# Two fused attention and expert layers on one core: the sums and reciprocals of the second layer's selection leave VectorE, and the slots are laid out anew

## The chip, the cores and the metric

The kernel runs on one NeuronCore of a Trainium2 chip. The core has TensorE (PE; its weight loads are listed apart as PEld), VectorE (DVE), ScalarE (ACT), GpSimd (POOL) and SyncE (SP, which issues most DMAs here). They run at the same time, each through its own list of instructions in order, and wait for each other by semaphores. The metric is the time of one execution on the device in microseconds, lower is better.

## What is computed

Input are x (16 batch rows of 112 tokens, 256 wide) and a context of 375 keys per batch row. There are two layers, each an attention over the context and an expert block, with gates in front of the sums. The core of the reference, names shortened:

```python
x = x + tanh(g_xattn[0]) * attention(layernorm(x), ctx)       # 16 heads of 16, softmax over 375 keys
x = x + tanh(g_ffn[0])   * moe(layernorm(x))                  # 8 experts 256-1024-256, the top 2 of a token
x = x + tanh(g_xattn[1]) * sparse_attention(layernorm(x), ctx)
x = x + tanh(g_ffn[1])   * small_experts(layernorm(x))        # 16 experts of 64, the top 4 of a token

def sparse_attention(...):
    scores = einsum('bhsd,bhnd->bhsn', Q, K) / SCALE
    topk_scores, topk_indices = top_k(scores, 32)             # 32 of 375
    sparse_weights = softmax(topk_scores)
    context = einsum('bhsk,bhskd->bhsd', sparse_weights, take(V, topk_indices))
```

Everything is float32.

## The kernel before

**Slots.** The 1792 (token, head) rows of a batch row are worked as 14 score tiles of 128 rows by 375 keys, one tile a slot, with `SLOTS = 14` slots per batch row and layer. An even slot and the odd one behind it are a pair. For a pair of the first layer (L0): TensorE computes the scores of both tiles (`sc`, L640), VectorE takes their row maxima (L1110), GpSimd negates and scales these (`negate`, L972, into `negm`), ScalarE takes the exponentials with a running sum into `den` (L826, `exps`), GpSimd raises the sums to the power -1 (L984) and scales the tiles (`scale`, L977). TensorE transposes a scaled tile (`transposes`, L649) `LAG` = 5 slots behind its scores, ScalarE copies it out into `pT` (`copy_pT`, L849), and PV0 and PV1 (`weighted`, L663) multiply the first and the second half of the tiles with the values. The tiles stand in a ring of `RING` = 6 buffers `etile`.

**The second layer (L1)** needs the 32 largest of 375. VectorE takes the eight largest of each tile (L1113, L1114, into `tops`); GpSimd negates the first; ScalarE takes the exponentials of the tile (L829) and of the eight (L831). Then `select` goes four rounds on VectorE: replace the last eight found by zero (L1132, into `rest`), find the next eight (L1140). Of the instructions in a round, one counts the semaphore `chain` on for the next to wait for; 12 such links make a pair. Ahead of the last round VectorE sums the 32 of both tiles into `den` (L1122), and between its two replacements it takes the reciprocals into `rden` (L1131). GpSimd's `keep` then subtracts `rest` from the tile, which leaves the 32 alone (L994), and scales by `rden` (L977). In an odd slot `keep` works for the pair of three slots before.

**Stages.** Around the 14 slots the projections and the rest are issued as named stages. `PLAN` is a table for each layer, slot to stages; `EARLY` stages go ahead of that slot's transposes on TensorE, those of `PLAN` behind them. K0 and K1 make the two halves of the next keys, Q0 and Q1 of the queries (Q0 and K0 one batch row ahead), V01 and V2 the values, O the output product, LN1F, LN2F, XN normalise and transpose for the expert block, GATE and GATE2 the router's logits and choice, RANK counts the tokens per expert (L738, L739), XB adds the gated output bias to x on GpSimd (L1006), LN1Q, LN2Q, XQ normalise for the next row's attention. PICK, KEYS, SEL, HWT, VAL are the small experts of L1.

**Expert tiles and events.** The experts of L0 work on three groups of 6, 6 and 4 batch rows. When a group's attention is done, its tokens are sorted by expert: BASE (first row of each expert), PUT (indirect DMAs on GpSimd's queue that scatter x rows into `tile_rows`, two for each batch row), ROWS (SyncE). Then tiles of 128 tokens run as units: R loads and transposes a tile (L775), U0 and U1 the first matrix (L785), D the second (L792), GpSimd adds the bias (L1012). Behind the last, GET (indirect gathers on GpSimd's queue, L1045, two for each batch row; the first waits for all stored rows) and ADD (VectorE adds them to x). PUT, GET and ADD go in `PUTS = 3` steps for a group, the GETs first and all ADDs behind them.

**The order.** `program()` yields one list of steps: at most one slot of each layer, some expert units and one event. Every engine goes through the same list and issues what of a step is its own. L1's slots go in pairs, as soon as their batch rows have been through ADD (`due_now`); L0's slots and the units fill in by the costs in `TENSOR` and `VECTOR`; `gated()` says when a group's dispatch starts. So one line of `PLAN` moves work on all engines. In the time line this gives: the first layer alone to 233 us, the tiles of group 0 to 441, the return of group 0 to 491, L0 alone again to 551, then L1 beside L0 and tiles, and L1 alone from 1550 to 1802 us.

## Time and profile before

| | |
|---|---|
| runs of the kernel before | 1848.25, 1849.94, 1855.5 us (median 1849.94) |
| the profiled execution | 1852.09 us, of it 1850.3 us span |
| busy, TensorE | 1437.3 us (78%) |
| busy, VectorE | 1206.0 us (65%) |
| busy, ScalarE | 881.2 us (48%) |
| busy, GpSimd | 902.0 us (49%) |
| chain that ended last, by engine | PE 33%, DVE 31%, POOL 13%, issue 10%, ACT 7% |

The shares are means over the whole span. The page also gives each engine's busy tenths in 40 slices; from slice 35 on VectorE is at 9 and TensorE at 6 to 7, from slice 7 to 10 it is the other way round. So each stage has its own limit, and rows are to be read by stage. Times in them are us from the span's start.

### The profile page before, as it was taken

How to read it: one execution, taken by the hardware profiler on the slowest of the kernel's cores; microseconds unless marked ns; L12 is line 12 of the kernel's file. 1: busy time of each engine (PE TensorE's matmuls, PEld its weight loads, DVE VectorE, ACT ScalarE, POOL GpSimd, SP SyncE). 2: the span in 40 equal slices, each digit the busy share in tenths (PEclk: the TensorE clock that was granted, in tenths of full speed). 3: DMA queues.
4: the chain of work that ended last, by engine and by line, in shares of the span. 5: the costliest groups of instructions: out<-in, count | busy, mean ns of one | idle time of the engine just before them, and what ended most of it. 6: DMA issues, size and time to landing. Idle time of an engine off the chain costs nothing.

```text
span 1850.3 us, 30740 instructions
## 1 busy us (share of the span) xinstructions
PE 1437.3 (78%) x9750; PEld 1048.4 (57%) x9750; DVE 1206.0 (65%) x3809; ACT 881.2 (48%) x2662; POOL 902.0 (49%) x1320
## 2 busy tenths in 40 slices
PE   5888869997788678898889467765899876657665
PEld 3656558885554446676666345533677664434443
DVE  2333321002435975578889588999876899999994
ACT  4676734443675435545545254532545443334431
POOL 4666651224664664444445555545444455444442
PEclk9898979998888769999999788876999996877687
DMA  6000047872000303453342100004265410000000
GB/s 208 10 18 10 18 148 267 274 263 93 20 15 9 120 30 120 137 195 117 128 153 68 50 1 12 3 9 134 86 225 182 152 61 6 12 11 3 9 3 5
DMA packets 56932, 156.61 MB, mean 85 GB/s; under 512 B 14946, under 2 KB 36052, under 8 KB 43604
## 3 DMA queue, kind: packets, MB, share of 16 engines
q1 hardware_dynamic: 53700, 147.30, 24.0%
q0 software_dynamic: 3072, 7.34, 1.3%
q8 instruction: 80, 1.31, 0.3%
q14 instruction: 80, 0.66, 0.1%
HBM read 140.20 MB, written 14.42 MB: 84 GB/s over the span
## 4 chain that ended last, share of the span: by engine, by line
PE 33%; DVE 31%; POOL 13%; issue 10%; ACT 7%; POOLq 4%; DVEq 2%; DMA 1%; ACTq 0%
DVE rest L1132 14%; PE mb L785 10%; PE mb L792 8%; DVE tops L1140 8%; POOL etile L977 6%; PE sc L640 5%; POOL rden L984 3%; PE tb L649 2%; DVE tops L1113 2%; POOLq L985 2%; PE mb L766 2%; PE mb L693 2%; DVE tops L1114 2%; POOL w L1045 1%; PE mb L746 1%
## 5 line engine op out<-in xcount | busy, mean ns | idle before, releaser
L994 POOL TENSOR_TENSOR etile<-etile,rest 128x375 f32<-128x375 f32 x224 | 215.1, 982 | 347.4 <-DVE rest L1132 346.5
L977 POOL TENSOR_TENSOR etile<-etile,rden 128x375 f32<-128x375 f32 x448 | 356.0, 816 | 40.4 <-issue 11.8
L1132 DVE MATCH_REPLACE8 rest<-tops,rest 128x375 f32<-128x375 f32 x672 | 354.6, 532 | 0.8 <-issue 0.8
L649 PE MATMUL tb<-ident,etile 128*125 128x128 f32 x1344 | 271.3, 325 | 99.0 <-POOL etile L977 95.8
L649 PEld LDWEIGHTS tb<-ident,etile 128*125 128x125 f32 x1344 | 212.1, 215 | 222.3 <-issue 202.2
L1140 DVE MAX8 tops<-rest 128x8 f32<-128x375 f32 x672 | 332.8, 536 | 0.0
L849 ACT ACTIVATE pT<-tb 125x384 f32<-125x384 f32 x448 | 217.0, 500 | 187.5 <-PE tb L649 185.9
L1110 DVE TENSOR_REDUCE top<-sc 128x2 f32<-128x750 f32 x112 | 104.5, 934 | 256.5 <-PE sc L640 256.1
L785 PE MATMUL mb<-xT,w 128*128 128x128 f32 x1600 | 197.1, 283 | 18.9 <-DVE X L1185 10.7
L785 PEld LDWEIGHTS mb<-xT,w 128*128 128x128 f32 x1600 | 193.0, 199 | 25.2 <-DVE X L1185 11.9
L829 ACT ACTIVATE etile<-sc,negm 128x375 f32<-128x375 f32 x224 | 128.8, 575 | 158.1 <-POOL negm L972 158.0
L792 PE MATMUL mb<-w,hT 128*128 128x256 f32 x800 | 187.7, 389 | 20.8 <-ACT qt L898 11.3
L792 PEld LDWEIGHTS mb<-w,hT 128*128 128x128 f32 x800 | 152.0, 194 | 44.9 <-ACT qt L898 12.9
L919 ACT ACTIVATE hT<-mb,b 128x128 f32<-128x128 f32 x400 | 114.4, 369 | 121.8 <-PE mb L785 121.5
L640 PE MATMUL sc<-kT,qs 32*128 32x375 f32 x512 | 135.0, 618 | 40.9 <-ACT etile L826 18.7
L826 ACT ACTIVATE etile<-sc,negm 128x375 f32<-128x375 f32 x224 | 127.8, 586 | 70.9 <-POOL negm L972 70.7
L640 PE MATMUL sc<-kT,qt 64*128 64x375 f32 (+1 forms) x384 | 131.2, 593 | 33.3 <-ACT etile L829 29.6
L1113 DVE MAX8 tops<-sc 128x8 f32<-128x375 f32 x112 | 61.4, 548 | 142.0 <-PE sc L640 141.4
L1012 POOL TENSOR_TENSOR yrow<-yrow,b 128x256 f32<-128x256 f32 x50 | 36.4, 729 | 195.2 <-ACT yrow L925 195.2
L693 PE MATMUL mb<-ctxT,wk 128*128 128x375 f32 x256 | 118.7, 596 | 9.1 <-DVE lrow L1190 3.6
L1132 DVE MATCH_REPLACE8 rest<-tops,etile 128x375 f32<-128x375 f32 x224 | 117.6, 532 | 0.0
L663 PE MATMUL mb<-pT,vz 125*32 125x112 f32 x3072 | 93.9, 275 | 24.0 <-ACT pT L849 22.6
(173 smaller groups left out, 2100.0 us busy)
## 6 DMA issues: line engine op xcount, KB each, us to landing
w<-in_w SPq DMA_DIRECT2D x100, 1024.0 KB, 5.0
ctxT<-in_ctxT SPq DMA_DIRECT2D x32, 375.0 KB, 3.0
b<-in_b SPq DMA_DIRECT2D x50, 128.0 KB, 4.3
xrow<-tile_rows SPq DMA_DIRECT2D x50, 128.0 KB, 4.4
tile_out<-yrow SPq DMA_DIRECT2D x50, 128.0 KB, 5.0
tile_rows<-w SPq DMA_DIRECT2D x3, 768.0 KB, 13.4
out_x<-out_row SPq DMA_DIRECT2D x16, 112.0 KB, 1.9
X<-in_x SPq DMA_DIRECT2D x1, 1680.0 KB, 10.5
```

The lines of the kernel that those rows point to most:

```text
L640: pe.matmul(sc[banks_of(layer, serial(step, layer))[0]][:, i, 0:KEYS], who, kT[layer][rows, c, :], start=True, stop=True)\
L649: mm = pe.transpose(tb[k][0:KCH, t * P:(t + 1) * P], etile[layer][g % RING][:, t * KCH:(t + 1) * KCH], ident[:])
L693: mm = pe.matmul(m[:, 0:KEYS], w[layer, "k"][:, c, oc * P:(oc + 1) * P], ctxT[layer][:, c, :], start=(c == 0), stop=(c == DC - 1))
L785: mm = pe.matmul(m[:, i * TILE:(i + 1) * TILE], w1[arg % 2][:, c, at:at + P], xT[:, c, :], start=(c == 0), stop=(c == DC - 1))
L792: mm = pe.matmul(m[:, 0:D], hT[:, i, :], w2[arg % 2][:, i, :], start=(i == 0), stop=(i == FT - 1))
L826: act.activation(e[:], src[:, s % 2, 0:KEYS], ACT.Exp, bias=bias_s, scale=SCALE, accum_out=den[0][:, s:s + 1]).then_inc(s_used[0], 1)
L829: act.activation(e[:], src[:, s % 2, 0:KEYS], ACT.Exp, bias=bias_s, scale=SCALE)\
L849: act.activation(dst, src, ACT.Copy).then_inc(t_copied[k], 1)
L977: pool.tensor_tensor(e[:], e[:], rden[layer][:, s:s + 1].broadcast_to([P, KEYS]), ALU.mult)\
L994: pool.tensor_tensor(e[:], e[:], rest[(g + i) % RESTS][:], ALU.subtract)
L1132: ins = dve.match_replace(z[:], top[:, 8 * r:8 * r + 8], z[:] if r else e[:], 0.0)
L1140: linked(dve.max(tops[:, s + i, 8 * r + 8:8 * r + 16], rest[(g + i) % RESTS][:]))
```

## The change

**Selection.** VectorE's sum and reciprocal go. ScalarE gets `total`: in an even slot, for the pair of four slots before, it waits for the pair's 12 links and copies the 32 of each tile with an accumulated sum (two activations of 128x32). GpSimd's `keep` is split: `only`, the two subtracts, stays in the odd slot, three behind; the new `keep` in the even slot, four behind, waits for ScalarE's sums, raises them to the power -1, and scales. In `select` the waits for links are set to match.

**Slots.** `LAG` goes from 5 to 6 and `RING` from 6 to 7, PV1 and PV0 one slot later, and both tables of `PLAN` are written anew. RANK of a batch row goes out of its slot 13 into slot 2 of the row behind it, and a group's dispatch waits for that slot.

**Events.** PUT, GET and ADD go one batch row (two DMAs) a step, the ADD of a row two steps behind its GET, and fewer steps stand between ROWS and the first unit (`REST_R` 6 to 3).

```diff
-LAG = 5
-RING = 6
+LAG = 6
+RING = 7
 RESTS = 4
...
-EARLY = {5: ("PV1",), 12: ("PV0",)}
+EARLY = {6: ("PV1",), 13: ("PV0",)}
+RANKED, NORMED = 2, 8
 PLAN = (
-    {0: ("Q1",), 1: ("K1",), 2: ("XB",), 4: ("LN1Q",), 5: ("LN2Q",), 6: ("O", "V01"), 7: ("LN1F", "V2", "XQ"),
-     8: ("LN2F",), 9: ("XN",), 10: ("GATE",), 11: ("K0",), 12: ("GATE2", "Q0"), 13: ("RANK", "BO", "BOX")},
-    {0: ("Q1", "HWT0"), 1: ("HWT1", "K1"), 2: ("XB", "VAL"), 6: ("O", "V01"), 7: ("LN1F", "V2"), 8: ("LN2F",),
-     9: ("XN", "LN1Q"), 10: ("KEYS0", "SEL", "LN2Q"), 11: ("KEYS1", "K0", "XQ"), 12: ("PICK", "Q0"),
-     13: ("BO", "BOX")},
+    {0: ("XB", "Q1"), RANKED: ("K1","RANK",), 4: ("LN1Q",), 5: ("LN2Q",), 7: ("O", "V01","LN1F"), 8: ("LN2F", "XQ"),
+     9: ("V2",), 10: ("XN","Q0"), 11: ("GATE",), 12: ("K0",), 13: ("GATE2", "BO", "BOX")},
+    {0: ("Q1", "HWT0"), 1: ("HWT1", "K1"), 2: ("XB", "VAL"), 7: ("O", "V01"), 8: ("LN1F", "V2"), 9: ("LN2F",),
+     10: ("XN", "LN1Q"), 11: ("KEYS0", "SEL", "LN2Q"), 12: ("KEYS1", "K0", "XQ"), 13: ("PICK", "Q0", "BO", "BOX")},
 )
 
-PREP_SLOTS = ((4, 5, 7, 11, 12, 13), (9, 10, 11, 12, 13))
+PREP_SLOTS = ((4, 5, 8, 9, 10, 12, 13), (10, 11, 12, 13))
-PUTS = 3
-REST_B, REST_R, REST_A = 1, 6, 0
+REST_B, REST_R = 1, 3
...
+        if stage == "RANK":
+            return n >= 2
...
-        return not self.slots or self.slots[0] > (FIRST[self.g + 1], SLOTS - 1)
+        return not self.slots or self.slots[0] > (FIRST[self.g + 1] + 1, RANKED)
...
-            self.waiting = [("GET", (self.g, i)) for i in range(PUTS)] + [None] * REST_A \
-                + [("ADD", (self.g, i)) for i in range(PUTS)]
+            size = SIZES[self.g]
+            self.waiting = [(stage, (self.g, i - ago)) for i in range(size + 2) for stage, ago in (("GET", 0), ("ADD", 2))
+                            if 0 <= i - ago < size]
...
+            def total(g):
+
+                act.wait_ge(chain, due(chain, LINKS))
+                for s in (g % SLOTS, g % SLOTS + 1):
+                    act.activation(spent[:, s, :], tops[:, s, :], ACT.Copy, accum_out=den[1][:, s:s + 1])\
+                        .then_inc(den_ready, 1)
...
+                if step.even(1) and (step.tiles(1) if step.slot(1) > 2 else step.finish(1)):
+                    total(serial(step, 1, 4))
...
             def keep(g):
 
+                s = g % SLOTS
+                pool.wait_ge(den_ready, due(den_ready, 2))
+                pool.tensor_tensor(rden[1][:, s:s + 2], den[1][:, s:s + 2], neg_one[:], ALU.pow)
+                pool.drain()
+                for i in range(2):
+                    scale(1, g + i)
+
+            def only(g):
+
                 for i in range(2):
                     pool.wait_ge(rest_ready, due(rest_ready))
                     e = etile[1][(g + i) % RING]
                     pool.tensor_tensor(e[:], e[:], rest[(g + i) % RESTS][:], ALU.subtract)
-                pool.drain()
-                for i in range(2):
-                    scale(1, g + i)
...
                 if step.odd(1) and (step.tiles(1) if step.slot(1) > 1 else step.finish(1)):
-                    keep(serial(step, 1, 3))
+                    only(serial(step, 1, 3))
+                if step.even(1) and (step.tiles(1) if step.slot(1) > 2 else step.finish(1)):
+                    keep(serial(step, 1, 4))
...
                 for r in rounds:
-                    if r == 3:
-                        dve.wait_ge(chain, links[0])
-                        dve.tensor_reduce(den[1][:, s:s + 2], tops[:, s:s + 2, :], AX.X, ALU.add)
                     for i in range(2):
                         e, z, top = etile[1][(g + i) % RING], rest[(g + i) % RESTS], tops[:, s + i, :]
                         if r == 0:
                             dve.wait_ge(exp_ready, due(exp_ready))
-                        elif r < 3:
-                            dve.wait_ge(chain, links[0] - 1)
-                        if r == 3 and i == 1:
-                            dve.drain()
-                            dve.reciprocal(rden[1][:, s:s + 2], den[1][:, s:s + 2])
+                        else:
+                            dve.wait_ge(chain, links[0] - 1 if r < 3 or i == 0 else links[0])
```

How the order moves, in three places. First TensorE in a batch row while the first layer runs alone, near the row's end, before:

```order
L640 MATMUL sc<-kT,qt 128x375 x2
L663 MATMUL mb<-pT,vz 32x112 x24
L649 MATMUL tb<-ident,etile_1 125x128 x3
L715 MATMUL mb<-xqT,wq 128x112 x2
L649 MATMUL tb<-ident,etile_2 125x128 x3
L738 MATMUL mb<-mask,before 112x8
L739 MATMUL mb<-count,ones_row 112x8
L738 MATMUL mb<-mask,ones_col 1x8
L739 MATMUL mb<-count,ones_row 1x8
L640 MATMUL sc<-kT,qs 128x375 x2
```

and now (`mask,before` and `count` are RANK, `pT,vz` is PV0, `ctxT,wk` K0 or K1, `xqT,wq` Q1):

```order
L695 MATMUL mb<-ctxT,wk 128x375 x2
L663 MATMUL mb<-pT,vz 32x112 x24
L649 MATMUL tb<-ident,etile_0 125x128 x3
L640 MATMUL sc<-kT,qs 128x375 x2
L649 MATMUL tb<-ident,etile_1 125x128 x3
L717 MATMUL mb<-xqT,wq 128x112 x2
L649 MATMUL tb<-ident,etile_2 125x128 x3
L640 MATMUL sc<-kT,qs 128x375 x2
L649 MATMUL tb<-ident,etile_3 125x128 x3
L695 MATMUL mb<-ctxT,wk 128x375 x2
L740 MATMUL mb<-mask,before 112x8
L741 MATMUL mb<-count,ones_row 112x8
```

PV0 stood behind the scores of the pair and now stands behind K0; RANK stood behind the transpose at the row's end and now stands three slots into the row behind, with two scores and K1 in between.

Second, GpSimd in one pair where the second layer runs alone, before (L972 is the negation, L994 the subtract, L977 the scaling):

```order
L972 TENSOR_SCALAR negm<-tops 128x2
L994 TENSOR_TENSOR etile_4<-etile_4,rest 128x375
L994 TENSOR_TENSOR etile_5<-etile_5,rest 128x375
L977 TENSOR_TENSOR etile_4<-etile_4,rden 128x375
L977 TENSOR_TENSOR etile_5<-etile_5,rden 128x375
L972 TENSOR_SCALAR negm<-tops 128x2
```

and now (L983 the negation, L1014 the subtract, L1004 the power, L988 the scaling):

```order
L1014 TENSOR_TENSOR etile_5<-etile_5,rest 128x375
L1014 TENSOR_TENSOR etile_6<-etile_6,rest 128x375
L983 TENSOR_SCALAR negm<-tops 128x2
L1004 TENSOR_TENSOR rden<-den,neg_one 128x2
L988 TENSOR_TENSOR etile_5<-etile_5,rden 128x375
L988 TENSOR_TENSOR etile_6<-etile_6,rden 128x375
```

The negation of the next pair went from behind the subtracts and scalings to between them, and the power is new.

Third, GpSimd where the gathers of group 0 stand beside a batch row of the first layer, before:

```order
L1012 TENSOR_TENSOR yrow<-yrow,b_1 128x256
L1045 DMA w_1<-tile_out,row_of 112x256 x8
L972 TENSOR_SCALAR negm<-top 128x2
L984 TENSOR_TENSOR rden<-den,neg_one 128x2
L977 TENSOR_TENSOR etile_4<-etile_4,rden 128x375
L977 TENSOR_TENSOR etile_5<-etile_5,rden 128x375
L1045 DMA w_1<-tile_out,row_of 112x256 x4
L972 TENSOR_SCALAR negm<-top 128x2
L984 TENSOR_TENSOR rden<-den,neg_one 128x2
L977 TENSOR_TENSOR etile_0<-etile_0,rden 128x375
L977 TENSOR_TENSOR etile_1<-etile_1,rden 128x375
L1006 TENSOR_TENSOR X<-X,bog 112x256
```

and now (L1062 is the gather, L995 the first layer's power, L1023 XB):

```order
L1029 TENSOR_TENSOR yrow<-yrow,b_1 128x256
L1062 DMA w_1<-tile_out,row_of 112x256 x4
L983 TENSOR_SCALAR negm<-top 128x2
L995 TENSOR_TENSOR rden<-den,neg_one 128x2
L988 TENSOR_TENSOR etile_5<-etile_5,rden 128x375
L988 TENSOR_TENSOR etile_6<-etile_6,rden 128x375
L1023 TENSOR_TENSOR X<-X,bog 112x256
L1062 DMA w_1<-tile_out,row_of 112x256 x2
L983 TENSOR_SCALAR negm<-top 128x2
L995 TENSOR_TENSOR rden<-den,neg_one 128x2
L988 TENSOR_TENSOR etile_0<-etile_0,rden 128x375
L988 TENSOR_TENSOR etile_1<-etile_1,rden 128x375
L1062 DMA w_1<-tile_out,row_of 112x256 x2
```

The twelve gathers stood in bunches of eight and four in this piece, and now stand as four, two, two and so on, each behind a pair's negation and weights.

## Rows read from the trace of the kernel before

**Rows 1.** Windows, L0 alone: us, busy (x count) per engine, PE clock, DMA share, GB/s

```profile
47.60:79.70 32.10, 28.88 (x216) 19.64 (x216) 11.15 (x29) 21.37 (x67) 19.63 (x33) 0.85 0.05 13
171.80:199.80 28.00, 24.06 (x215) 16.59 (x216) 11.21 (x30) 20.93 (x66) 19.64 (x33) 1.00 0.05 15
199.80:233.20 33.40, 29.51 (x225) 20.24 (x226) 13.23 (x41) 22.75 (x71) 19.70 (x33) 0.87 0.04 12
440.80:491.50 50.70, 29.69 (x231) 20.04 (x230) 19.20 (x45) 23.15 (x72) 33.19 (x46) 0.79 0.13 38
491.50:523.40 31.90, 28.64 (x215) 19.58 (x216) 11.56 (x29) 20.91 (x66) 19.73 (x33) 0.85 0.05 13
```

(The engines of a window stand in the order PE, PEld, DVE, ACT, POOL.)

**Rows 2.** Windows with the second layer, same columns

```profile
690.00:820.00 130.00, 116.52 (x811) 91.80 (x811) 79.05 (x259) 65.76 (x206) 54.56 (x79) 0.95 0.42 135
1310.00:1500.00 190.00, 171.78 (x1220) 141.05 (x1213) 146.48 (x480) 97.14 (x298) 83.17 (x112) 0.99 0.50 165
1550.00:1802.00 252.00, 169.94 (x958) 106.72 (x950) 244.03 (x804) 100.01 (x274) 119.77 (x163) 0.75 0.02 7
```

**Rows 3.** Line groups, PE, 47.6 to 233.2 us: busy, mean ns, idle before and its enders

```profile
L663 PE MATMUL mb<-pT,vz 125*32 125x112 f32 x576 | 16.9, 267 | 6.5 <-ACT pT L849 6.5
L707 PE MATMUL mb<-ident,xn0F 112*128 112x112 f32 x12 | 2.3, 273 | 5.5 <-DVE xn0F L1156 5.5
L738 PE MATMUL mb<-mask,before 112*112 112x8 f32 x12 | 2.0, 238 | 8.4 <-issue 7.1 <-DVE mask L1211 1.3
```

**Rows 4.** Windows around a fall of the granted clock, columns as in rows 1

```profile
132.30:139.10 6.80, 5.40 (x77) 3.89 (x78) 2.67 (x11) 4.78 (x15) 2.47 (x4) 1.00 0.00 1
139.10:142.50 3.40, 3.40 (x13) 2.62 (x12) 0.71 (x1) 2.69 (x8) 2.46 (x4) 0.50 0.00 0
```

**Rows 5.** Line groups by form, DVE, whole span

```profile
L1122 DVE TENSOR_REDUCE den<-tops 128x2 f32<-128x64 f32 x112 | 24.6, 220 | 3.9
L1131 DVE RECIPROCAL rden<-den 128x2 f32<-128x2 f32 x112 | 18.6, 166 | 10.2
```

**Rows 6.** Line L1113 (first maxima of an L1 pair): what ended DVE's idle time

```profile
  PE sc L640: 141.4, 43
```

**Rows 7.** Time line of one L1 pair alone: start, us, instruction, idle before

```profile
1641.09 1.91 POOL L994 TENSOR_TENSOR etile<-etile,rest 128x375 f32<-128x375 f32 x2 [4.37 <-DVE rest L1132]
1641.69 0.55 DVE L1113 MAX8 tops<-sc 128x8 f32<-128x375 f32 x1
1643.14 1.58 POOL L977 TENSOR_TENSOR etile<-etile,rden 128x375 f32<-128x375 f32 x2
1644.69 0.22 POOL L972 TENSOR_SCALAR negm<-tops 128x2 f32<-128x2 f32 x1
1646.31 2.84 PE L640 MATMUL sc<-kT,qt 128*128 128x375 f32 x4 [1.49 <-ACT etile L829]
1649.95 0.55 DVE L1113 MAX8 tops<-sc 128x8 f32<-128x375 f32 x1
```

**Rows 8.** Time line around the events of group 0: PUT's end, GETs, a wait

```profile
266.65 0.66 PE L775 MATMUL mb<-ident,xrow 128*128 128x128 f32 x2 [4.26 <-DMA xrow<-tile_rows]
...
445.56 1.07 POOL L1045 DMA_INDIRECT w<-tile_out,row_of  x1 [3.53 <-DMA tile_out<-yrow]
446.94 0.94 POOL L1045 DMA_INDIRECT w<-tile_out,row_of  x1 [0.30 <-issue]
...
458.95 0.97 PE L649 MATMUL tb<-ident,etile 128*125 128x128 f32 x3 [12.43 <-POOL etile L977]
```

**Rows 9.** Line groups by form, whole span: prices of the new operations' neighbours

```profile
L984 POOL TENSOR_TENSOR rden<-den,neg_one 128x2 f32<-128x2 f32 x112 | 81.1, 724 | 0.0
L831 ACT ACTIVATE tops<-tops,negm 128x8 f32<-128x8 f32 x224 | 68.0, 303 | 0.0
L826 ACT ACTIVATION_READ_ACCUMULATOR etile<-sc,negm 128x1 f32 x224 | 48.7, 217 | 0.0
L640 PE MATMUL sc<-kT,qt 64*128 64x375 f32 (+1 forms) x384 | 131.2, 593 | 33.3 <-ACT etile L829 29.6
```

More of the change, by code:

```diff
@@ L137, in todo @@
                     if self.has(layer, stage):
-                        out.append((layer, stage, n))
+                        out.append((layer, stage, n - 1 if stage == "RANK" else n))
         if not early:
@@ L160, in expert_units @@
         yield [("D", t)]
-def part_of(g, part):
-    first = [FIRST[g] + SIZES[g] * i // PUTS for i in range(PUTS + 1)]
-    return range(first[part], first[part + 1])
 def slots_of(layer):
@@ L461, in build @@
         exp_ready = sem("exp_ready")
+        den_ready = sem("den_ready")
         chain = sem("chain")
@@ L686, in run @@
                 if stage in ("PV0", "PV1"):
-                    weighted(layer, int(stage[2]), m, k)
+                    last = arg * SLOTS + 6 if stage == "PV0" else arg * SLOTS - 1
+                    weighted(layer, int(stage[2]), m, k, last)
                 if stage in ("K0", "K1"):
```

26 lines of the change are left out of this document (14 added, 12 removed).

## The prediction

> **What bounds the kernel now.** I read the profile by stage, since the busy shares of the whole span mix three regimes. First the windows of the first layer while it runs alone [rows 1]: of a batch row of 28.0 us at the full granted clock TensorE is busy 24.06 us, ScalarE 20.93, GpSimd 19.64, VectorE 11.21. So TensorE bounds it, and about 3.9 us per batch row are waits. Six such rows, from 47.6 to 233.2 us, take 185.6 us, 30.9 each and not 28.0: the granted clock of the first one shown and of the last is 0.85 and 0.87, that of the one with 28.0 is 1.00. Then the windows of the second layer [rows 2]: from 1550 to 1802 us, where it is alone, VectorE is busy 244.03 of 252.00 us and bounds the stage; from 1310 to 1500 us, beside expert tiles, TensorE is busy 90%, and from 690 to 820 us too. So time off VectorE is worth something in the pairs of the first kind only. The view of the line that starts a pair's selection tells how many those are [rows 6]: in 43 of 112 pairs VectorE sat idle before that line, for TensorE's scores, 141.4 us in all. In 69 it did not.
>
> **First layer alone: where TensorE waits.** The groups of TensorE between 47.6 and 233.2 us [rows 3] name three waits of some size: 6.5 us before the weighted values (the pT copy), 5.5 before the transpose of xn0F, 8.4 before the rank counts (the mask). The change moves the producer further ahead in all three. PV1 goes from slot 5, where nothing but a transpose stands behind the copy, to slot 6, behind two score matmuls; XN stands two slots behind LN2F instead of one, with V2 between; RANK goes three slots behind GATE2, with PV0, two scores and K1 between. Each now has over 2 us of matmuls ahead of it, against waits of about 1 us for each row (20.4 over six rows and three places), so I take all 20.4 us as covered. New exposure: PV0 moves from behind scores to behind K0, and with TensorE faster the third and fifth transposes of a row come up to ScalarE, which after the new Q1, exponentials and K1 is about as far along as TensorE. I allow 0.6 us per row, 3.6 in six. Net: **-16.8 us**.
>
> **The clock there.** The granted clock falls behind those waits: from 132.3 to 139.1 us TensorE was busy 5.40 of 6.80 us, and from 139.1 the clock was 0.50, the 1.2 GHz level, with TensorE busy throughout [rows 4]. Over six rows the half level costs 185.6 - 6 x 28.0 = 17.6 us. With the three waits gone I expect most but not all of it back, two thirds: **-11.7 us** (ends 0 and 17.6). The Trainium skill, "TensorE: Matmul & The Clock Gate", Part 1, says that the throttled level is the default and sustained activity releases it; by that rule alone all 17.6 would come back, and the sum would be 5.9 lower. That activity precedes a return to the full level is not what this row shows; it shows the fall.
>
> Batch rows 10 and 11 have the same waits [rows 1]: 2 x 2.8 = -5.6, and two thirds of 31.90 - 28.00 = -2.6 for the clock. Pieces of rows 7 and 12 that run alone have a rank and a PV1 wait each that go: -2. Together **-10.2 us**.
>
> **The events.** GpSimd's queue carries the scatters (PUT) and gathers (GET), 1.24 us each (0.94 and 0.30 to the next issue [rows 8]). Twelve gathers in three bunches now stand between negations and weights of the first layer, and TensorE waits 12.43 us behind one bunch of eight [rows 8]. The stretch from 440.8 to 491.5 us takes 50.7 us for a batch row of 28.0 [rows 1]. After, the gathers go out two at a time, one issue step in two. GpSimd's own work sets the floor: 12 x 1.24 + 19.7 [rows 1] + 3.5 for the stored rows [rows 8] = 38.1 us, so at best 50.7 - 38.1 = 12.6 us; I take **-10** (ends 0 and 12.6; nothing lost, since no DMA is added). For the first PUT, GpSimd issues the same twelve and SyncE's ROWS waits for all of them as before; BASE comes three slots later in TensorE's work, and less first-layer work of GpSimd stands between the twelve. TensorE starts the tiles at 266.65 [rows 8], 33.4 us after the last batch row in front of them (233.2); with the twelve scatters and a smaller share of GpSimd's own row it would be some 30: **-3**. Group 1 should gain a little in the same way (L1 goes on after the first ADD, with three gathers ahead of it and not six), group 2 lose, since two steps without any slot stand in VectorE's order ahead of an ADD and wait for a landing: 0 together, ends -10 and +10.
>
> **VectorE's selection.** Removed per pair are the reduction (220 ns), the reciprocal (166 ns) and the two idle stretches in front of them, 3.9 and 10.2 us over 112 [rows 5]: (24.6 + 18.6 + 3.9 + 10.2) / 112 = 0.51 us. Nothing is added on VectorE. In the 69 pairs that do not wait this is worth 35.3 us; in the 43 others it only lengthens the wait, so the ends are 35.3 and 57.3, or 0 if another engine comes up at once (a rival). **-35.3 us**.
>
> **What ScalarE and GpSimd get.** ScalarE: two activations with an accumulator per pair. The 128x32 form is not in this trace; between the 128x8 activation with 303 ns and accumulator reads of 217 ns [rows 9], twice, 1.0 us is the upper end, some 0.8 with overlap the lower. GpSimd: the power of 128x2, 724 ns, and a drain, 0.14 as between subtract and scale (1643.00 to 1643.14 [rows 7]): 0.87. Both engines are 40 to 48% busy where VectorE is full [rows 2], so the 100 us on each are hidden there; what would uncover them is order, not sum. ScalarE's wait for the 12 links of a pair stands at the head of an even slot. Behind it wait that slot's pT copies and evacuations, behind those the next exponentials. But VectorE ends those 12 links ahead of the pair's last two replacements, and those ahead of the next pair's maxima, and the next exponentials cannot start before these. GpSimd's loop gets shorter: in the alone stretch the subtracts of a pair (1.91 us) and both scales (1.58) stand ahead of the negation of the next pair, which starts at 1644.69, 3.0 us after the first of its maxima begins (1641.69); the scores that hang on it end at 1649.15, 0.80 us before VectorE takes them at 1649.95 [rows 7], 8.26 us after the maxima of the pair ahead. Now only the subtracts stand ahead, the power and scales come after. That gives the loop 1.58 us, against 0.51 that it loses. Scales are needed half a slot later too (the sixth slot, not the fifth). In the pairs where TensorE waits for second-layer exponentials, 29.6 us before those scores [rows 9], part of the wait goes: a quarter, **-7 us** (ends 0 and 29.6). In the tail one more power and one accumulator read stand in the last chain, minus one reduction and reciprocal: **+1**.
>
> **Sum.** -16.8 - 11.7 - 10.2 - 10 - 3 - 35.3 - 7 + 1 = -93.0. The profiled execution took 1852.1 us (span 1850.3), 0.1% over the median of the three runs, within them; 1852.1 - 93.0 = **1759 us**.
>
> The Trainium skill, "GPSIMD Engine Reference", section 4.1, speaks against one part: elementwise work belongs on VectorE, GpSimd being about half as fast. The trace agrees and is harsher: 724 ns against 166 for the two reciprocals. If time followed the engine's price, 112 x 0.558 = 62.5 us would be added and the 35.3 not gained: 1857 us. That hangs on GpSimd being in the loop, which is the slower rival below.
>
> **Rivals.** (1) The first layer does not speed up: ScalarE, 21 of 28 us busy there, becomes the next wait, and the clock goes on falling. For it: ScalarE's order is fixed and 85% full at 25 us per row. Against: its waits for TensorE, now some 7 us per row, close up too. It loses 16.8 + 11.7 + 10.2: 1798 us. Chance 0.14. (2) In the 69 pairs the scores come just 0.51 us later for VectorE, as the loop on ScalarE's new wait closes: 35.3 and 7 are lost, 1801 us. For it: the 0.80 us of slack above. Chance 0.10. (3) The events stall more than before, as ADDs in VectorE's order wait for gathers behind GpSimd's now longer queue; three groups at 15 us each: about 1804. Chance 0.04. (4) **Slower**: both additions come into the pair's loop and the earlier negation does not help. The loop is now 8.26 - 0.80 = 7.46 us; with 0.87 and 1.0 it is 9.3, so a pair takes 1.06 us more than now in 69 pairs: +73, and -35.3 and -7 are lost: 1759 + 42 + 73 = 1874. It decides from the point where the negation's 1.58 us are taken up by ScalarE's wait. Chance 0.06. (5) Gains and losses cancel (rivals 1 and 2 together): 1840, chance 0.04. That leaves 0.62 for the forecast.
>
> **How the numbers follow.** About 0.5% (9 us) is what a measurement here can tell from no change. Faster by more: 0.62 + 0.14 + 0.10 + 0.04 = 0.90; same 0.04; slower 0.06. The lower end takes all 57.3 instead of 35.3, the rest of the clock and half of what the negation could give more: 1759 - 37 = 1722. The upper end, 1808, holds rivals 1 to 3.
>
> **What would show it.** VectorE's pairs in the last alone stretch at 7.75 us and not 8.26; negation of a pair about 1.5 us after the first of its maxima begins and not 3.0, before the scales; first-layer rows at 25 to 26.5 us with granted clock above 0.95, no wait of over 0.7 us before the rank counts, xn0F or the weighted values; the row after the tiles of group 0 at about 40 us. Wrong: new idle time of VectorE before its first maximum of a pair in the last stretch, ended by TensorE behind ScalarE's accumulating activations, or rows of the first layer still near 28 us.

## The result and the profile after

The changed kernel takes 1807.14 us (median of 4 runs, 1802.41 to 1808.67) against 1849.1 before: a ratio of 0.976, 95% interval 0.973 to 0.979. That is 42 us gained, where 93 were forecast. The profiled execution took 1808.5 us, span 1806.8.

By stage first. Windows of the trace after, then of before where the stage isn't in [rows 1, 2]; columns as in [rows 1].

```profile
48.10:205.00 156.90, 146.61 (x1283) 99.37 (x1284) 64.69 (x172) 125.47 (x397) 117.64 (x198) 1.00 0.05 16
205.00:247.10 42.10, 17.06 (x119) 11.62 (x118) 13.05 (x43) 11.73 (x36) 26.46 (x37) 0.66 0.44 146
420.80:471.90 51.10, 36.71 (x278) 24.92 (x278) 19.09 (x48) 23.82 (x75) 33.12 (x46) 0.73 0.13 38
471.90:524.10 52.20, 48.77 (x430) 33.10 (x429) 21.49 (x59) 41.72 (x133) 39.23 (x66) 1.00 0.06 16
1262.80:1481.30 218.50, 189.82 (x1294) 154.39 (x1294) 156.61 (x489) 109.92 (x385) 99.64 (x135) 0.95 0.43 144
1524.20:1758.57 234.37, 162.77 (x880) 104.03 (x880) 228.27 (x712) 105.31 (x364) 133.15 (x183) 0.72 0.03 8
```

```profile
47.60:233.20 185.60, 162.69 (x1296) 110.83 (x1296) 69.90 (x186) 128.98 (x401) 118.03 (x198) 0.90 0.05 14
233.20:266.60 33.40, 18.93 (x109) 12.82 (x107) 8.81 (x27) 10.97 (x35) 23.33 (x32) 0.76 0.52 185
491.50:551.40 59.90, 52.71 (x429) 36.16 (x430) 22.76 (x58) 42.07 (x132) 39.36 (x66) 0.92 0.05 14
1311.40:1509.60 198.20, 177.96 (x1239) 146.31 (x1238) 152.59 (x503) 101.13 (x311) 85.44 (x116) 0.99 0.48 159
1560.70:1802.05 241.35, 162.87 (x922) 101.97 (x922) 233.95 (x765) 93.29 (x255) 113.76 (x157) 0.75 0.03 8
```

Read in pairs: six rows of the first layer alone went from 185.60 to 156.90 us, at clock 1.00; rows 10 and 11 from 59.90 to 52.20. From row 7's first maxima to the first tile it takes 42.10 us and not 33.40. The return of group 0 is unchanged (51.1 us from the last tile's last product to row 10, before from 440.4 to 491.5). Group 2's tiles take 218.50 and not 198.20. The last stretch went from 241.35 to 234.37.

In the last stretch a plain pair is as forecast. Its time line after (start, us, instruction, idle before):

```profile
1663.99 1.91 POOL L1014 TENSOR_TENSOR etile<-etile,rest 128x375 f32<-128x375 f32 x2 [3.62 <-DVE rest L1145]
1664.35 0.55 DVE L1132 MAX8 tops<-sc 128x8 f32<-128x375 f32 x1
1665.87 0.22 POOL L983 TENSOR_SCALAR negm<-tops 128x2 f32<-128x2 f32 x1
1666.92 1.58 POOL L988 TENSOR_TENSOR etile<-etile,rden 128x375 f32<-128x375 f32 x2
1667.49 2.84 PE L640 MATMUL sc<-kT,qt 128*128 128x375 f32 x4 [5.62 <-ACT etile L831]
1671.19 0.23 ACT L840 ACTIVATE spent<-tops 128x32 f32<-128x32 f32 x1 [3.27 <-DVE tops L1153]
1672.10 0.54 DVE L1132 MAX8 tops<-sc 128x8 f32<-128x375 f32 x1
```

The negation begins 1.5 us after the first maximum (before 3.0 [rows 7]), the scores end at 1670.33, 1.77 us before VectorE takes them, and a pair is 7.75 us and not 8.26. Yet a batch row of seven pairs there takes 61.3 to 61.8 us now and took 62.8 to 63.8 before: 1.3 to 2.3 us less, where seven times 0.51 is 3.6. And VectorE's wait for scores, over the whole span, is not smaller than it was, 149.5 us in 45 pairs (before 141.4 in 43 [rows 6]):

```profile
  PE sc L640: 149.5, 45
```

So the plain pairs did what was forecast, and something else in the new layout gave half of it back.

### The profile page after: what moved, and what is told of

Its sections match the earlier page's. It is cut to its first block, busy times and chain, and to the rows that moved or that the text cites. A ratio compares the mean times of both kernels' runs of the same rounds, so it can differ in the third digit from the quotient of the medians.

```text
span 1806.8 us, 30969 instructions
## 1 busy us (share of the span) xinstructions
PE 1423.9 (79%) x9750; PEld 1043.9 (58%) x9750; DVE 1177.8 (65%) x3585; ACT 929.3 (51%) x3110; POOL 979.4 (54%) x1432
## 4 chain that ended last, share of the span: by engine, by line
PE 38%; DVE 31%; POOL 11%; issue 7%; ACT 6%; POOLq 3%; DVEq 2%; DMA 1%; ACTq 0%
DVE rest L1145 14%; PE mb L787 10%; PE mb L794 10%; DVE tops L1153 8%; POOL etile L988 5%; PE sc L640 5%; PE tb L649 3%; ACT hT L928 2%; PE mb L701 2%; PE mb L695 2%; DVE tops L1132 2%; POOL rden L995 2%; DVE tops L1133 2%; POOLq L996 2%; PE mb L748 1%
## 5 line engine op out<-in xcount | busy, mean ns | idle before, releaser
L988 POOL TENSOR_TENSOR etile<-etile,rden 128x375 f32<-128x375 f32 x448 | 354.7, 813 | 49.2 <-issue 21.5
L1014 POOL TENSOR_TENSOR etile<-etile,rest 128x375 f32<-128x375 f32 x224 | 216.1, 986 | 226.9 <-DVE rest L1145 226.7
L649 PEld LDWEIGHTS tb<-ident,etile 128*125 128x125 f32 x1344 | 204.7, 213 | 149.9 <-issue 120.6
L649 PE MATMUL tb<-ident,etile 128*125 128x128 f32 x1344 | 266.4, 322 | 22.6 <-ACT pT L858 19.0
L640 PE MATMUL sc<-kT,qs 32*128 32x375 f32 x512 | 129.4, 600 | 70.9 <-ACT etile L831 27.4
L640 PE MATMUL sc<-kT,qt 64*128 64x375 f32 (+1 forms) x384 | 128.2, 590 | 59.0 <-ACT etile L831 54.7
L1132 DVE MAX8 tops<-sc 128x8 f32<-128x375 f32 x112 | 61.7, 551 | 151.1 <-PE sc L640 149.5
L701 PE MATMUL mb<-wv,ctxT 128*125 128x256 f32 x384 | 104.1, 411 | 17.7 <-DVE X L1198 15.9
L840 ACT ACTIVATE spent<-tops 128x32 f32<-128x32 f32 x224 | 50.0, 230 | 126.4 <-DVE tops L1153 126.2
```

Of the source, the lines that this page charges most:

```text
L640: pe.matmul(sc[banks_of(layer, serial(step, layer))[0]][:, i, 0:KEYS], who, kT[layer][rows, c, :], start=True, stop=True)\
L649: mm = pe.transpose(tb[k][0:KCH, t * P:(t + 1) * P], etile[layer][g % RING][:, t * KCH:(t + 1) * KCH], ident[:])
L701: mm = pe.matmul(m[0:KCH, (t % 2) * D:(t % 2 + 1) * D], ctxT[layer][:, c, t * KCH:(t + 1) * KCH], w[layer, "v"][:, c, :], start=(c == 0), ...
L988: pool.tensor_tensor(e[:], e[:], rden[layer][:, s:s + 1].broadcast_to([P, KEYS]), ALU.mult)\
L1014: pool.tensor_tensor(e[:], e[:], rest[(g + i) % RESTS][:], ALU.subtract)
```

## The experiments

Medians of four or more runs; the ratio to the kernel before, with its 95% interval, is in the last column. The kernel before was run again with each batch of experiments, with medians of 1849.1 to 1853.1 us, so a difference of a few us between batches is not evidence. A mixed step is one with a slot of each layer. In same slots an even slot of one layer stands beside an even one of the other, in opposite slots beside an odd one. A tile of group 2 is said to stand in the slot of the second layer in whose step its U0 and U1 are issued.

| run | us | ratio |
|---|---|---|
| selection alone, old layout | 1852.99 | 1.001 (0.998 to 1.004) |
| change without the selection | 1833.51 | 0.990 (0.986 to 0.993) |
| change, group 2's tiles in odd slots | 1799.44 | 0.971 (0.967 to 0.974) |
| change with the old events | 1783.94 | 0.962 (0.959 to 0.966) |
| change, opposite slots throughout | 1779.01 | 0.961 (0.957 to 0.964) |
| change, same slots throughout | 1823.03 | 0.983 (0.979 to 0.987) |
| before, opposite slots | 1854.78 | 1.001 (0.999 to 1.004) |
| change, transposes five slots behind | 1881.7 | 1.015 (1.011 to 1.019) |
| opposite, RANK in slot 0 | 1776.52 | 0.961 (0.958 to 0.965) |
| opposite, events in bunches | 1781.64 | 0.964 (0.960 to 0.967) |
| opposite, without the selection | 1814.5 | 0.982 (0.979 to 0.986) |
| opposite, sums at the slot's end | 1801.81 | 0.976 (0.972 to 0.980) |
| change, old second-layer table | 1764.82 | 0.953 (0.950 to 0.956) |
| opposite, old second-layer table | 1738.82 | 0.938 (0.935 to 0.941) |
| change, only normalisations moved back | 1785.64 | 0.964 (0.960 to 0.968) |
| the fastest, with an early scatter | 1740.4 | 0.939 (0.936 to 0.943) |

**Selection alone.** `total`, `keep`, `only` and `select` as changed, in the kernel before.

> The kernel before, with the new selection alone (sums on ScalarE, reciprocals on GpSimd, subtracts ahead of the next negation); slots, tables and events stay as before. Theory 1 (the selection gains, the new layout of the second layer loses it again): 30 to 45 us faster than before, about 1810, with pairs in the last stretch at 7.8 us. Theory 2 (ScalarE's new wait at the head of an even slot, or GpSimd's longer queue, eats the gain): within 15 us of before, 1835 to 1850, and TensorE's waits for exponentials grow.

It gained nothing over the whole, though rows of the last stretch got shorter (60.8 to 61.3 us, before 62.8 to 63.8). The transposes' wait for GpSimd's scalings, whole span, of this run, of before and of the change:

```profile
L653 PE MATMUL tb<-ident,etile 128*125 128x128 f32 x1344 | 274.0, 328 | 184.3 <-POOL etile L990 182.0 <-ACT pT L860 2.2
```

```profile
L649 PE MATMUL tb<-ident,etile 128*125 128x128 f32 x1344 | 271.3, 325 | 99.0 <-POOL etile L977 95.8 <-ACT pT L849 2.9
```

```profile
L649 PE MATMUL tb<-ident,etile 128*125 128x128 f32 x1344 | 266.4, 322 | 22.6 <-ACT pT L858 19.0 <-POOL etile L988 3.6
```

With scalings half a slot later and transposes still five slots behind, the wait went from 95.8 to 182.0 us; in the change, with the sixth slot, it is 3.6.

**The change without the selection.** The old `keep` and `select` in the changed kernel, `total` and `only` out.

> The changed kernel with the selection as it was (sum and reciprocal on VectorE, subtracts and scalings together in the odd slot), slots, tables and events stay new. If the selection is worth what was forecast (35 us and 7), it is 1845 to 1850; if it is worth only what the last stretch shows (1.5 us per batch row alone, some 25 us in all), 1830; if the new layout leaves it nothing, 1805 to 1810.

26.4 us slower than the change: the selection is worth something only with the sixth slot, and then less than the 42 forecast.

**Transposes five slots behind** in the changed kernel.

```diff
-LAG = 6
-RING = 7
+LAG = 5
+RING = 6
...
-EARLY = {6: ("PV1",), 13: ("PV0",)}
+EARLY = {5: ("PV1",), 12: ("PV0",)}
```

> The changed kernel with transposes five slots behind again (ring of six, PV1 at slot 5, PV0 at 12), all else as changed. If the new selection needs the sixth slot (as the run of the selection alone, which gained nothing, suggests), TensorE waits for GpSimd's scalings again, in the mixed stretches above all, and the first layer's PV1 for its copy: 1825 to 1840. If the tables alone carry the gain: 1805 to 1812.

74.6 us slower than the change, and slower than before. The transposes wait 167.0 us for scalings again:

```profile
L649 PE MATMUL tb<-ident,etile 128*125 128x128 f32 x1344 | 276.2, 329 | 169.4 <-POOL etile L988 167.0 <-ACT pT L858 2.3
```

Even the first layer alone needs the sixth slot: its rows took 30.5 us and not 26.1, and PV1 and PV0 waited 21.3 us for their copies in six rows (before 6.5 [rows 3]; line groups of TensorE, 49.1 to 232.1 us):

```profile
L663 PE MATMUL mb<-pT,vz 125*32 125x112 f32 x576 | 23.2, 328 | 21.3 <-ACT pT L858 21.3
```

The transpose of xn0F and RANK had no wait in this run, so their moves hold, but without the sixth slot a row is only 0.4 us shorter than the 30.9 of before. The sixth slot with the old tables was not run.

**Group 2's tiles in odd slots.** One more empty step ahead of them.

```diff
-REST_B, REST_R = 1, 3
+REST_B, REST_R = 1, (3, 3, 4)
...
-                + [("ROWS", self.g)] + [None] * REST_R
+                + [("ROWS", self.g)] + [None] * REST_R[self.g]
```

> The changed kernel with one more empty step ahead of the tiles of group 2 alone, so that the first matrix of a tile falls into odd slots of the second layer again (11 of 14) and not into even ones (14 of 14). Theory A (the tiles' phase against the pairs' scores costs the 15 us that batch rows 9 to 12 of the second layer lose against before): these rows go from 255 us to about 240 and the whole to about 1793. Theory B (the loss is ScalarE's and GpSimd's longer lists, whatever the phase): within 4 us of 1807.

Rows 9 to 11 of the second layer went from 255.0 to 246.1 us, 9 of the expected 15. TensorE issues a pair's scores at the head of the even slot's step, so U0 and U1 of an odd slot stand right ahead of the next scores, and those of an even slot behind the pair's own. VectorE's wait for scores over these rows fell from 59.6 to 44.6 us, and its wait for gathered rows grew from 7.5 to 11.5.

**The old events** (`part_of`, `PUTS = 3`, GETs ahead of ADDs).

> The changed kernel with scatters, gathers and additions in three bunches for a group as before, all gathers ahead of the additions; the later start of a dispatch and the shorter rest stay. If the interleaving is what makes the dispatch of group 0 9 us longer, its time from batch row 7 to the first tile goes from 42 to about 36 us. If the return of group 0 gains nothing from the interleaving, batch row 9 stays at 47 to 51 us. If the interleaving does what was forecast, batch row 9 gets 8 to 10 us longer. The whole: 1800 to 1815, as the phase of the tiles changes too.

23 us faster than the change, but not where expected: the dispatch of group 0 stayed at 41.7 us and row 9 at 47.0. The gain was in rows 5 to 7 of the second layer (258.5 to 235.5 us). In this run the first layer's pairs stand in the odd slots of the second layer's in all mixed steps; in the change only in the first 17 of 47. That gave the theory of the next three runs, that this phase of the two layers is what counts.

**Opposite and same slots.** `REST_R` of (3, 4, 3) as above turns the second mixed stretch; for "same" an empty slot in `PREP_SLOTS` of the second layer, beside it, turns the first; in the kernel before, `HOLD = 11, 13` (for `12, 0`) lets the second layer start one step earlier.

> The changed kernel with one more empty step ahead of the tiles of group 1 alone. With it the first layer's pairs stand in the odd slots of the second layer's in all 45 mixed steps (in the changed kernel only in the first 17 of 47), and 12 of 14 tiles of group 2 begin in odd slots. Scatters, gathers and additions stay interleaved. Theory A (the phase of the two layers, not the bunching, is what made the run with the old events faster): batch rows 5 to 7 of the second layer take some 20 us less than in the changed kernel, rows 9 to 11 some 8 less: about 1780. Theory B (bunches of gathers are better than single rows): 1797 to 1803, as only group 2's tiles gain.

> The changed kernel with the first layer's pairs in the same slots as the second layer's in all 46 mixed steps, as in the kernel before (an empty slot ahead of the second layer's first row, and an empty step in group 1's dispatch). Theory A: the 15 us that batch row 0 of the second layer gained against before (88.8 to 73.6) are lost, and some of row 1's: 1822 to 1835. If the gain there comes from the selection and the sixth slot, it stays at 1805 to 1812.

> The kernel before, unchanged but for the second layer's first batch row, which starts one step earlier; so the two layers' pairs stand in opposite slots in all 49 mixed steps, and 13 of 14 tiles of group 2 begin in even slots (before: 12 in odd). Theory A: rows 0 and 1 of the second layer gain about 15 us, rows 5 to 7 some 10 to 20, group 2's tiles lose about 8: 1820 to 1835. If opposite slots help only with transposes six slots behind, 1845 to 1860.

1779, 1823 and 1855: the two phases, of the layers and of group 2's tiles, which turn with it, move the changed kernel by 44 us. The trace of the change alone shows the layers' part, as it has both phases: from the first maximum of a second-layer pair to that of the next, beside a pair of the first layer and with no tile or event, it takes 9.43 us in opposite slots (5 such pairs) and 11.77 in same ones (6).

The total of 1779 is as expected, the place is not. Rows 5 to 7 took 258.6 us in opposite slots and 258.5 in the change; rows 0 to 4 went from 404.3 to 394.2 and rows 9 to 11 from 255.0 to 231.1. But the last are not the same work: three of group 2's 14 tiles run ahead of row 9 in that run (352 matmuls of U0 and U1 in these rows and not 448).

For the kernel before, no change in the whole does not mean that the phase is nothing there. Such a pair went from 12.08 us (13) to 10.96 (12), and row 0 from 88.9 to 79.2, but group 2's tiles went into even slots, and rows 9 to 11 from 240.0 to 252.8. The run does not separate the two; the transposes' wait for scalings stayed at 94.8 us.

Row 0 of the second layer beside the first, with pairs in the same slots, then in opposite ones (the change): windows of the two, then VectorE's line group of the first maxima in each.

```profile
543.80:629.10 85.30, 65.71 (x347) 39.72 (x347) 65.59 (x205) 42.89 (x146) 45.50 (x71) 0.66 0.20 62
```

```profile
537.90:611.50 73.60, 57.35 (x388) 37.03 (x392) 65.10 (x205) 46.38 (x154) 45.57 (x71) 0.83 0.19 61
```

```profile
L1132 DVE MAX8 tops<-sc 128x8 f32<-128x375 f32 x8 | 4.4, 551 | 12.8 <-PE sc L640 12.8
```

```profile
L1132 DVE MAX8 tops<-sc 128x8 f32<-128x375 f32 x8 | 4.4, 549 | 4.1 <-PE sc L640 4.1
```

VectorE's busy time is the same (65.6 and 65.1 us). In the same slots the scores of both layers are issued together, VectorE waits 12.8 us for the second layer's, and the granted clock is 0.66; in opposite slots 4.1 us and 0.83. Whether the lower clock is a cause of the longer row or follows from its waits was not separated.

**Three more on the opposite version.** RANK in slot 0 (`{0: ("XB", "Q1", "RANK"), 2: ("K1",)`), scatters and gathers in bunches (with `REST_R` set so that the phases stay), and the old selection.

> As the run with opposite slots throughout (1779), but RANK in slot 0 of the row behind it and not in slot 2, so that every dispatch starts two slots earlier (one more empty step keeps group 2's tiles in odd slots). If the later start is what makes the dispatch of group 0 9 us longer than before, its time from batch row 7 to the first tile goes from 43 to about 37 us; rows of the first layer alone stay at 26.1, or get up to 1 us longer, since TensorE comes to RANK sooner behind GATE2. If the dispatch is longer for its single scatters, it stays at 43. The whole: 1770 to 1785.

> Opposite slots throughout and odd slots for 11 of 14 tiles of group 2, as in the run with 1779, but scatters, gathers and additions in three bunches for a group as before. If bunching or not is nothing to the time, within 6 us of 1779; if the interleaving gains as forecast (10 us in the return of group 0 and something in the others), 1785 to 1795.

> Opposite slots throughout (the run with 1779) with the selection as before on VectorE. If the selection is worth 2 to 3 us for each batch row of the second layer that VectorE bounds, as the first such pair of runs gave (26 us), 1800 to 1808. If more of the kernel is bound by VectorE now and it comes near the forecast 42, 1815 to 1821.

The first scatter came 3.6 us earlier in the row, the first tile no earlier (43.1 us after row 7 began): a miss. Bunches or single rows are the same to 2.6 us, so bunching had no part in the gain of the old events. The selection is worth 35.5 us here.

**Sums at the end of the slot's list.** The call of `total` behind the last stages of the step.

> Opposite slots throughout (the run with 1779), with ScalarE's two sums of a pair at the end of their slot's list, behind the copies of transposes and all else of that slot, and not at its head. If ScalarE's wait at the head holds up what hangs on it, 5 to 15 us faster: 1764 to 1774. If the wait is over before anything behind it is due, within 4 us of 1779; if GpSimd's power and scalings now come late for the transposes, slower by 5 or more.

22.8 us slower. GpSimd's power waits for the sums in the same slot, and with them the negations behind it; line groups of GpSimd in this run, then in the one with 1779:

```profile
L1004 POOL TENSOR_TENSOR rden<-den,neg_one 128x2 f32<-128x2 f32 x112 | 81.0, 723 | 260.8 <-ACT spent L840 260.4
```

```profile
L1004 POOL TENSOR_TENSOR rden<-den,neg_one 128x2 f32<-128x2 f32 x112 | 81.2, 725 | 0.0
```

So of the two places the head of the list is the better one.

**The old second-layer table** from slot 7 on (but for V2, which stays in 8), in the change (phases kept by `HOLD = 11, 13`) and in the opposite version.

```diff
-    {0: ("Q1", "HWT0"), 1: ("HWT1", "K1"), 2: ("XB", "VAL"), 7: ("O", "V01"), 8: ("LN1F", "V2"), 9: ("LN2F",),
-     10: ("XN", "LN1Q"), 11: ("KEYS0", "SEL", "LN2Q"), 12: ("KEYS1", "K0", "XQ"), 13: ("PICK", "Q0", "BO", "BOX")},
+    {0: ("Q1", "HWT0"), 1: ("HWT1", "K1"), 2: ("XB", "VAL"), 7: ("O", "V01", "LN1F"), 8: ("LN2F", "V2"),
+     9: ("XN", "LN1Q"), 10: ("KEYS0", "SEL", "LN2Q"), 11: ("KEYS1", "K0", "XQ"), 12: ("PICK", "Q0"),
+     13: ("BO", "BOX")},
```

> The changed kernel with the second layer's stages behind slot 7 one slot earlier, where the kernel before had them (normalisations in slots 8 and 10 and not 9 and 11, router choice in 12 and not 13); its first row starts so that the phases of the two layers and of the tiles stay as in the changed kernel (17 mixed steps opposite, 30 in the same slots, 13 of 14 tiles of group 2 in even slots). Theory C (VectorE's normalisations and sigmoids run twice to four times as long in odd slots, beside GpSimd's subtractions: 1.3 us for each batch row): xn1Q and xn1F at 0.40 us, rows of the last stretch at 60.2 to 60.8 us and not 61.3 to 61.8, the whole 1790 to 1800. If those operations are slow beside any work of GpSimd, which has some in even slots too now: 0.6 us and more each, within 5 us of 1807.

> The same table of the second layer with opposite slots throughout (all 47 mixed steps) and 10 of 14 tiles of group 2 in odd slots. If theory C and the phases are independent, 10 to 15 us under the 1779 of the run with opposite slots: 1764 to 1770, and the fastest kernel of the study. If the stages in even slots collide with the other layer's scores there, 1775 to 1790.

1764.8 and 1738.8: 42 and 40 us gained, where 7 to 17 and 10 to 15 were expected, and the second is the fastest of the study. In the first, rows of the last stretch take 59.2 to 59.9 us, 3.7 less than before in the mean; so the 3.6 of the selection are all there once the table is the old one. Line groups by form of VectorE in the last stretch, of the change (1524.2 to 1708.8 us), then of the first of these runs (1484.4 to 1662.9), three batch rows each:

```profile
L1169 DVE TENSOR_SCALAR xn1Q<-X,mv1Q,rstd1Q 112x256 f32<-112x256 f32 x3 | 2.3, 777 | 0.0
L1169 DVE TENSOR_SCALAR xn1F<-X,mv1F,rstd1F 112x256 f32<-112x256 f32 x3 | 2.3, 771 | 0.0
L1233 DVE TENSOR_SCALAR sexp<-sexp 112x16 f32<-112x16 f32 x3 | 2.0, 653 | 0.0
```

```profile
L1170 DVE TENSOR_SCALAR xn1F<-X,mv1F,rstd1F 112x256 f32<-112x256 f32 x3 | 1.2, 398 | 0.0
L1170 DVE TENSOR_SCALAR xn1Q<-X,mv1Q,rstd1Q 112x256 f32<-112x256 f32 x3 | 1.2, 397 | 0.0
L1234 DVE TENSOR_SCALAR sexp<-sexp 112x16 f32<-112x16 f32 x3 | 0.5, 159 | 0.0
```

In odd slots, where GpSimd's subtracts run, three operations take 2.20 us per batch row and not 0.95. In the whole trace of the change 26 of the second layer's 32 normalisations overlap a GpSimd subtract of a tile and take 765 to 1143 ns; the other six, alone or beside GpSimd's small operations and DMA issues, take 402 to 428. Of the 26, the 25 that overlap subtracts alone each end 147 to 151 ns after the end of the subtract that was running when they began. By the Trainium skill, "SBUF — State Buffer", section "SBUF: two separate sides", VectorE and GpSimd share a pair of ports as an exclusive lock, which a VectorE operation in a two-port mode or with two inputs in SBUF, or a GpSimd operation, holds for its whole instruction while the other waits. The trace agrees in that these operations end only behind the subtract; no row shows in which mode they run.

**Only the normalisations moved back** (LN1F in 7, LN2F 8, LN1Q 9, LN2Q 10; the rest from slot 10 on as changed).

> The changed kernel with only the second layer's normalisations one slot earlier, in even slots (LN1F 7, LN2F 8, LN1Q 9, LN2Q 10); XN, the keys, the selection of experts and PICK stay in 10 to 13 as in the changed kernel, and so do all phases (17 opposite, 30 in the same slots, 14 tiles of group 2 in even slots). xn1 should be back at 0.40 us, sexp stay at 0.65. If slow normalisations are what the table costs, most of the 42 us that the run with the whole table gained: 1770 to 1785. If the later keys, PICK and the waits for hid are it, 1792 to 1802.

21.5 of the 42 us. The other 20.8 come with XN, KEYS, SEL, PICK and the next row's K0, XQ and Q0 back in their old places. VectorE's longer operations account for a part of each. The normalisations of the second layer take 22.9 us in the change, 14.3 in this run and 14.7 with the whole old table (13.6 before): 8.6 of the 21.5. `sexp`, `pdrop` and `selw` of the router's choice take 21.8, 22.3 and 13.2 us in the same three: 9.1 of the 20.8. The 26 of these that took over 260 ns in the change each ended 24 to 36 ns behind a subtract of GpSimd; one `pdrop` of 112x4, with two subtracts beside it, took 2052 ns where 170 is usual. The rest of the 42 is not attributed. The transposes' wait for the weighted hidden values grew in the change, and PICK, which now stands in slot 13 one slot ahead of HWT0, looks like the reason (before, the change, the old table in the change, and this run):

```profile
L761 PE MATMUL mb<-ident,hid 112*128 112x112 f32 x128 | 23.9, 326 | 12.9 <-POOL hid L1023 12.9
```

```profile
L763 PE MATMUL mb<-ident,hid 112*128 112x112 f32 x128 | 26.4, 352 | 48.6 <-POOL hid L1040 45.1 <-ACT hT L928 3.4
```

```profile
L764 PE MATMUL mb<-ident,hid 112*128 112x112 f32 x128 | 25.5, 341 | 46.7 <-POOL hid L1041 36.1 <-ACT qt L908 7.2 <-ACT hT L929 3.4
```

```profile
L764 PE MATMUL mb<-ident,hid 112*128 112x112 f32 x128 | 24.8, 334 | 39.1 <-POOL hid L1041 34.3 <-ACT hT L929 3.4 <-ACT qt L908 1.3
```

But this run, with PICK still in slot 13, has 34.3 us of it, no more than the 36.1 with PICK in 12. So PICK's place is not what lengthened that wait, and the wait explains none of the 20.8.

**An early scatter** in the fastest version: one `indirect_dma_start` of zeros into `tile_out` on GpSimd at the program's start.

> The fastest version so far (1739), with one more scatter on GpSimd's queue at the program's start (zeros into rows of a scratch tensor that are all written again before they are read), so that the first scatter of group 0 isn't the first of the program. If the 5.6 us that GpSimd's drain stands behind that scatter is a cost of the first one alone, it goes to about 0.9, and the time from batch row 7 to the first tile from 42 to about 37 us; the whole 1733 to 1737. If the drain waits for the scatter's own transfers under the load of that moment, nothing changes.

Nothing changed: the drain behind the first scatters of group 0, which GpSimd's program has between the power and the scalings, took 5.99 us again. In the change (time line of GpSimd, then windows):

```profile
219.29 0.95 POOL L1052 DMA_INDIRECT tile_rows<-kept,row_of  x1 [0.30 <-issue]
...
226.85 1.58 POOL L988 TENSOR_TENSOR etile<-etile,rden 128x375 f32<-128x375 f32 x2 [5.61 <-issue]
```

```profile
215.00:222.00 7.00, 7.00 (x70) 4.98 (x69) 4.70 (x18) 2.89 (x10) 5.36 (x8) 0.75 0.96 304
222.00:228.00 6.00, 1.59 (x10) 0.84 (x9) 0.94 (x1) 1.47 (x5) 1.15 (x2) 0.77 1.01 389
```

The DMA engines were full (share 0.96 to 1.01), mostly with the first tiles' weights, when the scatter went out, and GpSimd stood still until 226.85. With the old events the same drain, behind four scatters, took 5.28 us at a share of 1.02. In the kernel before, the first such drain came behind eight scatters, at 255.25 us with a share of 0.42 in the 7 us ahead of it, and took 1.10. That fits the load as the cause, but it was not tried by itself.

## Why the prediction was wrong

Two steps failed: the events, forecast at -13 and measured at +8.7 us, and the second layer's table, which had no term and cost 42. The phases of the two layers and of group 2's tiles, which were not seen, turned part of it either way. That the stated range reaches to 1808 is owed to rivals 1 to 3, none of which came: that 1807 lies in it is luck.

- **First layer alone** (forecast -16.8 and -11.7, together -28.5): measured -28.7. That the sum held is luck, as two errors cancel: TensorE's idle time fell from 22.9 to 10.3 us (window minus busy), by 12.6 and not 16.8, and its busy time by 16.1 and not 11.7, as the clock came back whole and not by two thirds. Rows 10 and 11: -7.7 measured, -8.2 forecast with their clock. PV1 and PV0 still wait 7.0 us for copies in six rows, 1.2 a row, which was taken as covered, with 0.7 as the most (line group of TensorE, 48.1 to 205 us):

```profile
L663 PE MATMUL mb<-pT,vz 125*32 125x112 f32 x576 | 16.3, 261 | 7.0 <-ACT pT L858 7.0
```

  All this needs the sixth slot, as the run with five shows; what the sixth slot would give with the old tables is open.
- **The events** (-10 and -3): 0.0 and +8.7. This step failed. The floor of 38.1 us added GpSimd's gathers and its own work, but a scaling behind a fresh gather waits 0.90 to 1.04 us and not 0.14 (in the trace before, 1.22 and 1.04), and TensorE's wait of 12.43 us behind one bunch came back as 3.3, 3.6, 2.5 and 4.0 us behind several, with the clock at 0.73 (before 0.79). At the dispatch the first scatter goes out 12.8 us into the row and not 10.1, and the scatters take 24.5 us from the first to the last and not 18.7, 5.6 of it the one drain. TensorE is idle 25.0 of the 42.1 us, where it was 14.5 of 33.4, most of it in one wait for the first tile's rows (4.26 before [rows 8]):

```profile
247.07 0.66 PE L777 MATMUL mb<-ident,xrow 128*128 128x128 f32 x2 [23.48 <-DMA xrow<-tile_rows]
```

  Bunches alone and an earlier start alone do not bring it back (41.7 and 43.1 us to the first tile).
- **VectorE's selection** (-35.3) and **the earlier negation** (-7): 26.4 measured in the change for both together, 35.5 in opposite slots. The price per pair was right (0.51). The negation came as early as forecast, but the wait that it was to shorten, 29.6 us before those scores [rows 9], is 54.7 in the change (whole span):

```profile
L640 PE MATMUL sc<-kT,qt 64*128 64x375 f32 (+1 forms) x384 | 128.2, 590 | 59.0 <-ACT etile L831 54.7 <-ACT etile L828 4.4
```

  TensorE no longer waits 95.8 us at the transposes, and waits here instead for part of that; with five slots it was 4.4 here and 167.0 there. So no gain of the negation by itself is shown. The tail's +1 was -0.1 (48.3 us from the last maxima to the end before, 48.2 after).
- **What was costed at nothing.** The second layer's table, where the normalisations and what stands behind them go one slot later, had no term. It is the largest error: 42 us lost. Half of it came back with the normalisations alone, and 17.7 us in all are VectorE operations that take longer beside GpSimd's tile-wide ones (8.6 and 9.1 us); the other 25 us are not attributed.
- **What was not seen.** The new order puts the first mixed stretch into opposite slots: 16 us gained (1807.1 against 1823.0 with the same slots throughout). Group 2's tiles fell into even slots: 8 us lost (1807.1 against 1799.4 in odd ones).
- **The sum.** 51 us are missing from the forecast: 42 (table) + 21.7 (events) + 8 (group 2's phase) - 16 (first stretch) = 55.7. This leaves out the selection, 26.4 and not 42.3; with its 15.9 it would be 71.6, some 20 us more than the 51. The runs are not additive (the selection is worth 26.4 or 35.5 by the phase), so this is no closed account. The lower end of the range adds up to 39 (22.0 + 5.9 + 11.3) and not 37; nothing hangs on that.
- **The rivals.** Rivals 1 to 3 gave 1798, 1801 and 1804, near the measurement, and none was it. Rival 1: the first layer did speed up. Rival 2: in the last stretch scores end 1.77 us ahead of VectorE, not late. Rival 3: the events did stall, but not through additions that wait for gathers; that wait of VectorE fell from 22.9 to 12.4 us (whole span, before and after):

```profile
L1254 DVE SCALAR_TENSOR_TENSOR X<-w,w_of,X 112x256 f32<-112x256 f32 x32 | 21.0, 692 | 23.6 <-DMA w<-tile_out,row_of 22.9
```

```profile
L1267 DVE SCALAR_TENSOR_TENSOR X<-w,w_of,X 112x256 f32<-112x256 f32 x32 | 22.2, 695 | 13.8 <-DMA w<-tile_out,row_of 12.4
```

  Rival 4's loop through ScalarE and GpSimd showed only where ScalarE's sums come late, in the run with the sums at the slot's end.

## What to carry to other kernels

When a change re-times a whole table, each engine's new neighbours are terms of the sum too: here moving stages by one slot cost 42 us, more than the 26 to 36 that the new operations gained. With two pipelines of period two on one core, try both phases before judging anything else; one empty step was worth 28 us, and the phase also decided what an unrelated edit, the old events, seemed to gain. And a part that gains nothing alone (the selection, in the old layout) may still be worth 35 us once the wait that it lengthens is covered.

## What the runs showed of the hardware

- A VectorE operation of 112x16 elements (`sexp`) took 653 ns in the odd slots of GpSimd's subtracts and 159 ns in even ones; the normalisations of 112x256 took 771 to 777 and 397 to 398, and ended 147 to 151 ns behind the subtract that they overlapped.
- The granted clock of a mixed stretch was 0.66 in same slots and 0.83 in opposite ones, with 65.6 and 65.1 us of VectorE's work in it.
- A drain on GpSimd behind a fresh gather took 0.90 to 1.04 us, and behind the first scatters of group 0, while the DMA engines were full, 5.61 and 5.99, against 0.14 otherwise.
